# One level of Strassen's scheme over pairs of row tiles in a fused norm, sparse attention product and feed-forward product

**Profile.** One profiled execution on the slowest core, in us unless ns is written; L12 is line 12 of the kernel. 1 busy time (PEld: TensorE's weight loads), 2 busy tenths in 40 slices (PEclk: granted clock), 3 DMA queues, 4 the chain that ended last, 5 costly groups with the idle time before them and its releaser, 6 DMA issues.

```text
span 1164.6 us, 14402 instructions; the slowest of 8 cores (1158.8 to 1164.6 us)
## 1 busy us (share of the span) xinstructions
PE 1119.9 (96%) x5172; PEld 566.0 (49%) x5172; DVE 760.3 (65%) x540; ACT 444.5 (38%) x378; POOL 366.9 (32%) x388
## 2 busy tenths in 40 slices
PE   3679999999999999999999999999999999999998
PEld 1234444444545555555555555555555555555554
DVE  0003111116998999999998887877878787887811
ACT  0000000003344845646556363635364545455230
POOL 3111111111486823515334141414150413233131
PEclk9898999999999999999999999999999999999999
DMA  7999999999998869486475656555555647372100
GB/s 105 194 174 195 196 189 183 189 181 169 207 202 168 168 152 166 103 161 120 103 156 116 132 102 134 106 124 101 118 111 106 124 94 149 69 154 71 38 19 28
DMA packets 43270, 156.47 MB, mean 134 GB/s; under 512 B 5056, under 2 KB 5056, under 8 KB 35136
## 3 DMA queue, kind: packets, MB, share of 16 engines
q0 software_dynamic: 22176, 113.29, 56.4%
q1 hardware_dynamic: 21024, 42.26, 11.4%
HBM read 245.74 MB, written 16.78 MB: 225 GB/s over the span
## 4 chain that ended last, share of the span: by engine, by line
PE 79%; DMA 9%; POOL 4%; issue 3%; DVE 2%; ACT 1%; POOLq 0%; DVEq 0%; ACTq 0%
PE ps L256 30%; PE ps L252 30%; PE ps L312 15%; DMA w1r<-w_in 5%; DMA WmT<-W_in 4%; POOL WmT L726 2%; PE ps L240 1%; DVE S L372 1%; PE ps L335 1%; ACT w1r L544 1%; PE ps L233 1%; PE ps L297 0%; POOL yb L735 0%; POOL yb L732 0%; POOL aux L743 0%
## 5 line engine op out<-in xcount | busy, mean ns | idle before, releaser
L372 DVE TENSOR_REDUCE S<-w1r 128x128 f32<-128x4096 f32 x80 | 352.5, 4412 | 16.0 <-ACT w1r L544 15.8
L252 PE MATMUL ps<-Ab,w2T 128*128 128x512 bf16 x864 | 327.5, 379 | 0.0
L256 PE MATMUL ps<-WmT,w2T 128*128 128x512 bf16 x864 | 327.5, 379 | 0.0
L312 PE MATMUL ps<-w2T,w1r 128*128 128x512 bf16 x832 | 182.7, 382 | 5.3 <-DMA w1r<-w_in 5.3
L544 ACT ACTIVATE w1r<-xi 128x4096 f32<-128x4096 bf16 x16 | 58.0, 3624 | 299.7 <-DMA xi<-x_in 250.4
L358 DVE TENSOR_TENSOR Ab<-ps,aux 128x512 bf16<-128x512 f32 x32 | 20.0, 684 | 212.7 <-PE ps L312 210.1
L544 ACT ACTIVATE w1r<-w2T 128x4096 f32<-128x4096 bf16 x32 | 115.9, 3623 | 91.2 <-DVE S L372 91.2
L252 PE MATMUL ps<-Ab,xi 128*128 128x512 bf16 x384 | 145.5, 379 | 0.0
L256 PE MATMUL ps<-WmT,xi 128*128 128x512 bf16 x384 | 145.5, 379 | 0.0
L252 PE MATMUL ps<-Ab,w1r 128*128 128x512 bf16 x384 | 145.5, 379 | 0.0
L256 PE MATMUL ps<-WmT,w1r 128*128 128x512 bf16 x384 | 145.5, 379 | 0.0
(11 more groups left out here) (83 smaller groups left out, 1060.5 us busy)
## 6 DMA issues: line engine op xcount, KB each, us to landing
w1r<-w_in POOLq DMA_DIRECT2D x64, 512.0 KB, 22.2
w2T<-x_in POOLq DMA_DIRECT2D x32, 1024.0 KB, 10.6
w1r<-x_in POOLq DMA_DIRECT2D x16, 1024.0 KB, 9.8
aux<-xres_in SPq DMA_DIRECT2D x64, 256.0 KB, 3.9
out_t<-aux SPq DMA_DIRECT2D x64, 256.0 KB, 5.4
xi<-x_in POOLq DMA_DIRECT2D x15, 1024.0 KB, 10.4
aux<-sm_in SPq DMA_DIRECT2D x16, 512.0 KB, 12.9
w2T<-w_in POOLq DMA_DIRECT2D x8, 512.0 KB, 29.9
```

Of the source, the lines that this page charges most:

```text
L252: m = t.matmul(unit_bank(y_unit(i))[:, :], xc(i, c), Ab32[:, c, :], start=(c == 0), stop=(c == SC - 1))
L256: m = t.matmul(unit_bank(f_unit(i))[:, :], xc(i, c), WmT32[:, c, :], start=(c == 0), stop=(c == SC - 1))
L312: i = t.matmul(ps[(b % 2) * 4 + j][:, :], w1s[:, n % 8, dd, j * 128:(j + 1) * 128], w2T32[:, d, :], start=(d == 0), stop=(d == SC - 1))
L372: v.tensor_reduce(dst, src.rearrange("p (h k l) -> p k h l", h=8, l=4), AX.XY, ALU.add).then_inc(read, 1)
```

**Timings so far.**

| what | value |
|---|---|
| median of 3 runs | 1170.64 us (1165.54 to 1172.04) |
| profiled execution, slowest core | span 1164.6 us (cores: 1158.8 to 1164.6 us) |
| TensorE matmul | 1119.9 us busy, 96% of the span |
| VectorE / ScalarE / GpSimd | 760.3 / 444.5 / 366.9 us busy |
| granted TensorE clock, mean of a core | 0.992 to 0.994 |
| queue of GpSimd's DMAs / of SyncE's | 56.4% / 11.4% of 16 engines |

**Task.**

```python
x = L0_attn_x                                  # (2, 4096, 4096) f32: 8192 rows
xn = _layernorm(x, axis=-1)                    # no affine, eps 1e-5
attn = jnp.einsum('ds,td->st', w1, w2) * sparse_mask       # 4096 x 4096
y = jax.nn.gelu(jnp.einsum('bds,st->bdt', xn, attn) + b2, approximate=False)
f = jnp.einsum('bsh,oh->bso', xn, W * mask)    # mask: uint8, W: 4096 x 4096
return x + y + f
```

**Patch.** Tiles 6 to 63 are taken in 29 pairs, a (even) and b (odd). Rows are split by tile, the 4096 features into halves of 2048, and the 512 columns into halves of 256. The two matrices lie side by side, so that one matmul's 512 columns are 256 of `Ab` and 256 of W. A pair then has seven products of 16 matmuls in place of eight. With a = (a1, a2) and b = (b1, b2), the left sides are a1, a2, b2, S1 = b1 + b2, S2 = S1 - a1, S4 = a2 - S2 (VectorE) and S3 = a1 - b1 (GpSimd, written over b1); the right sides T1 to T4 are made once. One bank takes P1, P6, P7 and P4 in turn, another P5 and P3; ScalarE takes a scaled copy (a snapshot) of the running sum between them, and GpSimd adds it to the result later. A pair has its own group of statistics: VectorE reduces the two tiles' squares as before, and S1 and S4 in place of x; a product with a matrix of 1/4096 in f32 sums over partitions, one transpose follows, and GpSimd takes the power -0.5 in place of ScalarE's square root and VectorE's reciprocal. Tiles 0 to 5 keep the two products; their row sums come from TensorE. Only tiles 0 to 3 do their y products ahead of the f products. GpSimd masks the first half of W, VectorE the second. Outputs and the residual move in halves of 256 columns, and b2 is loaded for every unit of output. x lies in 16 blocks of 2048 features; a plan fixed at build time assigns them.

```diff
+HS = 256
+NSTD = 6
+NP = (RC - NSTD) // 2
+BL = 2048
...
+def product_events():
+    names = [("Y", i) for i in range(4)] + [("F", i) for i in range(4)]
+    names += [("Y", 4), ("F", 4), ("Y", 5), ("F", 5)]
+    for p in range(NP):
+        names.append(("P1", p))
+        if p > 0:
+            names.append(("P4", p - 1))
+        names += [("P6", p), ("P5", p), ("P7", p), ("P3", p), ("P2", p)]
+    names.append(("P4", NP - 1))
+    return {n: k + 1 for k, n in enumerate(names)}
...
+        def bank(u):
+            k, n = u
+            if k == "Y":
+                return ps[(0, 1, 2, 3, 1, 3)[n]]
+            if k == "F":
+                return ps[(4, 5, 6, 0, 2, 4)[n]]
+            at = 3 * (n % 2)
+            return ps[at + {"C11": 1, "C12": 2, "C21": 0, "C22": 0}[k]]
...
-                bank_free(y_unit(i))
-                bank_free(f_unit(i))
-                t.wait_ge(x_ld[i % XS], x_count(i))
-                for c in range(SC):
-                    m = t.matmul(unit_bank(y_unit(i))[:, :], xc(i, c),
-                                 Ab32[:, c, :], start=(c == 0), stop=(c == SC - 1))
-                    if c == SC - 1:
-                        m.then_inc(unit_mm, 1)
-                    m = t.matmul(unit_bank(f_unit(i))[:, :], xc(i, c),
-                                 WmT32[:, c, :], start=(c == 0), stop=(c == SC - 1))
-                    if c == SC - 1:
-                        m.then_inc(unit_mm, 1)
-                    if group_at(i, c) is not None:
-                        group_product(group_at(i, c))
...
             def group_product(g):
+                small_free(("g", g))
+                last = {0: ("q0", "x1", "q1"), 1: ("x3", "q3"), 2: ("q5", "x5")}.get(
+                    g, (f"q{tile_a(g - 3)}", ))
+                t.wait_ge(s_sum, max(sum_no[n] for n in last))
+                for j in range(4):
+                    at = 32 * j
+                    m = t.matmul(ps[7][at:at + 32, 0:128], oned[:, 0:32],
+                                 S4v[:, g % 2, :, at:at + 32], start=True, stop=(g < 3),
+                                 tile_position=(0, at))
+                if g >= 3:
+                    for j in range(4):
+                        at = 32 * j
+                        m = t.matmul(ps[7][at:at + 32, 64:96], oned[:, 0:32],
+                                     S4v[:, g % 2, 3, at:at + 32], start=False, stop=True,
+                                     tile_position=(0, at))
...
+            def rhs(name, c):
+                if name == "B11":
+                    return AW4[:, :, c, 0:HS]
+                if name == "B21":
+                    return AW4[:, :, HC + c, 0:HS]
+                if name == "B22":
+                    return AW4[:, :, HC + c, HS:TS]
+                if name == "T3":
+                    return AW4[:, :, c, HS:TS]
+                return {"T1": T1, "T2": T2, "T4": T4}[name][:, :, c, :]
+            def run(out, blk, b_name, first, last, at=None, g=None):
+                for c in range(HC):
+                    m = t.matmul(out[:, :], bchunk(blk, c), rhs(b_name, c),
+                                 start=(first and c == 0), stop=(last and c == HC - 1),
+                                 skip_group_check=True)
+                    if c == at:
+                        group_product(g)
+                m.then_inc(prod, 1)
+            def product_4(p):
+                t.wait_ge(fin, fin_no["C22", p])
+                if p == 0:
+                    t.wait_ge(tw_op, 3)
+                run(bank(("C22", p)), place["b", p][1], "T4", False, True)
+            def pair(p):
+                A, B, C = bank(("C22", p)), bank(("C11", p)), bank(("C12", p))
+                if p == 0:
+                    t.wait_ge(fin, fin_no["F", 3])
+                elif p == 1:
+                    t.wait_ge(fin, fin_no["Y", 5])
+                else:
+                    t.wait_ge(fin, fin_no["C21", p - 2])
+                t.wait_ge(x_ld[tile_a(p) % 8], x_count(tile_a(p)))
+                run(A, place["a", p][0], "B11", True, False,
+                    at=HC - 1 if p == 0 else 3, g=group_of(p))
+                if p > 0:
+                    product_4(p - 1)
+                t.wait_ge(snap, snap_no["C11", p] + 1)
+                t.wait_ge(s_op, 3 * p + 2)
+                if p == 0:
+                    t.wait_ge(ta_op, 12)
+                    t.wait_ge(tw_op, 2)
+                run(A, place["S2", p][0], "T2", False, False)
+                if p == 0:
+                    t.wait_ge(fin, fin_no["F", 4])
+                elif p == 1:
+                    t.wait_ge(fin, fin_no["F", 1])
+                else:
+                    t.wait_ge(fin, fin_no["C12", p - 2])
+                t.wait_ge(s_op, 3 * p + 1)
+                run(C, place["S1", p][0], "T1", True, False)
+                t.wait_ge(snap, snap_no["C12", p] + 1)
+                t.wait_ge(s3_op, 4 * p + 4)
+                if p == 0:
+                    t.wait_ge(t3_op, 2)
+                run(A, place["b", p][0], "T3", False, False)
+                t.wait_ge(snap, snap_no["C22", p] + 1)
+                t.wait_ge(s_op, 3 * p + 3)
+                run(C, place["S4", p][0], "B22", False, True)
+                if p == 0:
+                    t.wait_ge(fin, fin_no["Y", 4])
+                elif p == 1:
+                    t.wait_ge(fin, fin_no["F", 5])
+                else:
+                    t.wait_ge(fin, fin_no["C11", p - 2])
+                run(B, place["a", p][1], "B21", True, True)
...
+            def w_mask_piece(q):
+                v.wait_ge(W_ld[q], 16)
+                v.wait_ge(fm_ld[q], 16)
+                w = AW[:, SC * TS + q * 2048:SC * TS + (q + 1) * 2048]
+                v.tensor_tensor(w, w, fms(q), ALU.mult).then_inc(w_mask_v, 1)
+            def square_stat(i):
+                v.wait_ge(x_sq, square_no[i])
+                counted(f"q{i}")
+                v.tensor_reduce(S4v[:, i // 2 % 2, i % 2, :],
+                                xsq.rearrange("p (h k l) -> p k h l", h=8, l=4),
+                                AX.XY, ALU.add).then_inc(s_sum, 1)
+            def pair_x_stat(p, name):
+                k = {"S1": 3, "S4": 2}[name]
+                v.wait_ge(s_op, 3 * p + (1 if name == "S1" else 3))
+                counted((name, p))
+                v.tensor_reduce(S4v[:, group_of(p) % 2, k, :],
+                                block(place[name, p][0]).rearrange(
+                                    "p (h k l) -> p k h l", h=4, l=4),
+                                AX.XY, ALU.add).then_inc(s_sum, 1)
+            def sum_1(p):
+                v.wait_ge(x_ld[tile_b(p) % 8], x_count(tile_b(p)))
+                v.wait_ge(prod, after["S1", p][0])
+                if after["S1", p][1] >= 0:
+                    v.wait_ge(s3_op, 4 * after["S1", p][1] + 4)
+                b0, b1 = place["b", p]
+                v.tensor_tensor(block(place["S1", p][0]), block(b0), block(b1),
+                                ALU.add).then_inc(s_op, 1)
...
+            def group_chain(g):
+                v.wait_ge(small_mm, small_no["g", g] + 1)
+                v.transpose(R[:, :], ps[7][:, 0:128]).then_inc(small_ev, 1)
+                v.wait_ge(small_ev, small_no["g", g] + 1)
+                R4 = R.ap().rearrange("p (k t) -> p k t", t=32)
+                ex2, mean = R4[:, 0:2, 0], R4[:, 2:4, 0]
+                step(v.scalar_tensor_tensor(st(g, 0), mean, -1.0, mean, ALU.mult, ALU.mult))
+                done()
+                v.scalar_tensor_tensor(st(g, 2), ex2, EPS, st(g, 0), ALU.add,
+                                       ALU.add).then_inc(var_set, 1)
+                v.wait_ge(rs_set, g + 1)
+                v.scalar_tensor_tensor(st(g, 6), mean, -1.0, st(g, 4), ALU.mult,
+                                       ALU.mult).then_inc(st_set, 1)
+            def final(u):
+                k, n = u
+                v.wait_ge(prod, event[{"Y": "Y", "F": "F", "C11": "P2", "C12": "P3",
+                                       "C22": "P7", "C21": "P4"}[k], n])
+                v.wait_ge(pre_op, unit_no[u] + 1)
+                if k in ("C11", "C12", "C22"):
+                    v.wait_ge(sn_op, snap_no[k, n] + 1)
+                v.scalar_tensor_tensor(slot(u), bank(u)[:, :], rstd(unit_tile(u)), slot(u),
+                                       ALU.mult, ALU.add).then_inc(fin, 1)
...
+            for p in range(NP):
+                if p > 0:
+                    final(("C11", p - 1))
+                group_chain(group_of(p))
+                if p + 1 < NP:
+                    sum_1(p + 1)
+                    pair_x_stat(p + 1, "S1")
+                if p > 0:
+                    final(("C21", p - 1))
+                if p + 1 < NP:
+                    square_stat(tile_b(p + 1))
+                    sum_2(p + 1)
+                    sum_4(p + 1)
+                    pair_x_stat(p + 1, "S4")
+                    square_stat(tile_a(p + 1))
+                final(("C22", p))
+                final(("C12", p))
```

(189 more changed lines are left out.)

1048 lines of the change are left out of this document (506 added, 542 removed).

**Estimate beforehand.** TensorE was taken to bound the kernel through all row tiles: 1170.6 - 100 (fewer matmuls) + 12 (f32 products) + 15 (first tiles) + 2 (tail) = about 1099 us; predicted 1098 us, range 1073 to 1132.

**Outcome.** Run time went up by 4.8%.

| | before | changed |
|---|---|---|
| median | 1171.34 us (4 runs) | 1224.13 us (1223.09 to 1227.49, 4 runs) |
| ratio | | 1.048, 95% interval 1.0449 to 1.0511: slower |
| profiled execution, slowest core | 1164.6 us | 1223.1 us |
| TensorE matmul, busy | 1119.9 us | 1074.3 us |
| granted TensorE clock, mean of a core | 0.992 to 0.994 | 0.953 to 0.961 |

The account below looks back on a forecast made before the run.

Parts of the forecast that it names:

- TensorE bounds the kernel, 112 matmuls take 24.2 us, 100 us come off.: Row tile pairs: TensorE sets the pace; 112 matmuls replace 128 (27.6 us), saving 3.46 us times 29 pairs.
- 0.4 forecast: Pairs on TensorE: each group's f32 product gives back about 0.4 us a pair, 12 us in all.
- The loop from one load over square, reduction and final operation to the next load is about 22 us: it fits, narrowly.: Pairs: load of x, square, reduction, final and store of a slot to next load, about 22 us, under 24.2 us.
- VectorE's share: Pairs: VectorE's reductions, final operations, small ones and sums take 22 us a pair, or 26 us with slow sums.
- the faster rate of the bf16 sums: VectorE in pairs: three sums of 2048 bf16 elements run at half the up to 8 us of the f32-operand rate.
- GpSimd some 17 us a pair.: Pairs: GpSimd's eleven additions, four of half size, and four pieces of S3 take some 17 us.
- The other side, "bf16 sums slow, GpSimd slows beside them, about 28 us a pair, 1190 us": Pairs: VectorE and its waits set about 28 us, 20 us lost at start, kernel 1190 us; slower given 0.05.
- The first tiles 15 us.: Kernel start: only four y products cover W's loading and masking, and the first pair waits for x; costs 15 us.
- A longer tail, 2 us.: Kernel end: a longer tail gives back 2 us.

**Why the prediction was wrong.**

The main cause of the outcome: the pairs never became shorter than two tiles had been, because they are paced by loops of waits across queues that work in order and not by TensorE, and the first six tiles became 49 us longer. The changed kernel takes 1224.1 us against 1171.3; its 29 pairs last 808.4 us against 803.7 before. In the pairs 100 us of matmuls went, and 19 us of the statistics' f32 products, about 19 us of a lower granted clock and 67 us of waits came, which leaves 5 us more than before. That loops and not an engine's load pace the pairs is read from the trace; the runs show that VectorE's load does not, and show no order that frees them.

- **"TensorE bounds the kernel, 112 matmuls take 24.2 us, 100 us come off."** The count and the rate were right: TensorE is busy for 671.2 of 730 us in the pairs, about 25.5 us a pair with the f32 products (0.67 us a pair, 0.4 forecast) and a granted clock of 0.97. The clock was a term that the forecast put at nothing, without a reason; it is the remaining 0.66 us a pair, 19 us over 29 pairs. TensorE also waits 2.2 us a pair (58.8 us in 730), and so 27.8 us go by for a pair, 27.7 for two tiles before. The shortest pairs take 25.1 us, each beside one of 29.7 us or more.
- **"The loop from one load over square, reduction and final operation to the next load is about 22 us: it fits, narrowly."** This is the step that failed. The 22 us followed one loop, given without its terms, and took the other queues as free. The loop that the trace of the changed kernel shows in its pairs was another: load of b 8.7 us, ScalarE's squares of b 3.6, snapshot and prepared term some 1.5, and 13.5 us of GpSimd's additions that stand ahead of the next load of b in its order, 27.4 us together. All 26 squares of b between 450 and 1180 us waited for their load. No engine in the loop is full: GpSimd is busy for 518 of 730 us. It was not the only one: with the snapshot, the load of b and two stores moved, no square waited for a load any more, and the pair still took 27.35 us, now in a loop over two stores (7.9 and 10.0 us), the residual's load and GpSimd's additions.
- **VectorE's share.** The forecast of some 22 us a pair was right (582.5 of 730 us, 22.2 a pair at 27.8), and so was the faster rate of the bf16 sums, but only with GpSimd silent: 1225 ns for the first sum, a mean of 2077 for the third, which runs beside GpSimd's additions, and single ones of those take 2.1 and 2.3 us in place of 1.27. "SBUF — State Buffer" of the Trainium skill, in "SBUF: two separate sides", has VectorE's operations with two SBUF inputs and GpSimd's exclude each other for a whole instruction; the trace agrees in that both lengthen. "VectorE: DVE Perf Modes" of the Trainium skill, in the perf-mode tier table, gives 1224 ns for such an operation on 2048 bf16 elements; the first sum here takes 1225. It did not decide the time: with most of two reductions left out, 3.5 us a pair less for VectorE, the kernel took 1225.9 us.
- **"GpSimd some 17 us a pair."** It is busy 19.7 us (518.2 of 730 us), as its additions lengthen beside VectorE's sums: means of 1420 and 1510 ns in place of 1275.
- **The other side, "bf16 sums slow, GpSimd slows beside them, about 28 us a pair, 1190 us".** By its own terms this is about 1202 us and not 1190: 1170.6, 0.4 us more for each of 29 pairs, and 20. The 28 us came true mostly by another cause. The sums were near the fast rate and VectorE was not the limit. That GpSimd slows was right, and 1.8 us of the loop of 27.4 are this. The loop through GpSimd's order held the pair, in part: with most of S3 left out, 3.5 us a pair less for GpSimd and 1.7 us less in the loop, the pair fell to 26.65 us and the kernel to 1194.8 us. This does not tell the loop from GpSimd's load as a whole.
- **"The first tiles 15 us."** They cost 48.9, of which 32 are idle time of TensorE and 17 busy time. The forecast weighed how busy the engines were there, where much of the loss was the order of each queue: TensorE waited 11.8 us for a sum of tile 3 that VectorE took only behind two final operations that waited for GpSimd's masks, 11.7 us for a bank whose final operation waited for a slot, and 11.5 us for the sums of tile 5, and the granted clock of the 20 us stretches that hold these waits was 0.66 or 0.67. With the order of the first tiles' work changed alone, at three such places, the first product of the pairs began 21 us earlier, but the first pair then waited for its own squares and sums, and the kernel took 1213.6 us. What else lies behind the 48.9 us is shown by no run.
- **"A longer tail, 2 us."** 4.9 us: final operation, gelu, addition and store follow the last product one by one.

What stays open: which loops lie just under the first, and how much of them is GpSimd slowed beside VectorE, which no run took away. Moving ScalarE's snapshot ahead of the squares alone gave 6.4 us, the load of b earlier alone 5.4 us in one run, neither clear of noise, and in both the pair stayed at 27.65; moving the snapshot, the load and two stores gave 0.4 us a pair; moving the prepared terms ahead of the squares made it 29.3. Each order removed one wait and made another, through the squares, the buffers of prepared terms or the slots, of which there are six for four units a pair. No run reached TensorE's 25 us a pair, so it is not shown that an order exists which does.

**What to carry to other kernels.**

When a change shortens the bounding engine's work by an eighth, each loop of load, use, release and next load has to be added up in the order in which each queue issues, for all queues, with what merely stands ahead in it; engines at 70 to 90% of the new period are no proof of room. A load put at the end of a busy queue closes such a loop, and work at the start of another queue that waits for that load passes the delay on to everybody. Leaving out work of one engine is a useful question beside reordering, since no instruction changes its place in a queue: here it cleared VectorE's load, where changes of order made new waits. It is not clean either, as the work left out can lie in the loop itself.

**What the runs showed of the hardware that was not expected.**

- A store of 128 KB has a median of 3.7 us in the changed kernel and of 7.7 us where the load of b was issued earlier and two stores one behind the other, so that they ran beside the loads of x, with the same bytes a pair; single ones took 8.2 us.
- Where TensorE waited 11 to 12 us at one time, the granted clock of the 20 us stretch was 0.66 to 0.67; in the pairs, with waits of 2 to 5 us, the mean is 0.97, against 1.00 in their place before. Behind a wait of 4.4 us that ended at 865.9 us it was 0.50, which is 1.2 GHz, in the stretch from 866 to 870 us, and 32 matmuls took 9.7 us in place of 7.1.
- The f32 products of a group's statistics, 128 columns wide and 32 wide at four column positions each, take 0.43 and 0.24 us on TensorE, together 19 us over 29 pairs.
